# Ordering and instruction-width changes at four places of a four-block graph network on one core

### Which function is being tuned?

```python
h = relu(layernorm(x))
x = x + L0(h)      # 3 x: h = h @ Ws_self + (segment_sum(h[src], dst) / deg) @ Ws_neigh + b
h = relu(layernorm(x))
x = x + L1(h)      # 3 x: the same with relu, then rows divided by their norm
h = relu(layernorm(x))
for head in range(8):                      # L2, attention
    Wx = h @ Ws[head] + Wb[head]
    s = leaky_relu(Wx[dst] @ a_dst + Wx[src] @ a_src + a_b[head])
    out_head = segment_sum(softmax_over_dst(s)[:, None] * Wx[src], dst)
x = x + concat(out_heads)
h = relu(layernorm(x))
x = x + relu(h @ W_self.T + (segment_sum(h[src], dst) / deg) @ W_neigh.T + b)
```

### Which lines change?

It acts at four places. Start: the edge keys are computed straight from the int32 edge list; the conversion to float32, now used only by a fallback for unusual inputs, is placed behind the counting; two rounding instructions become one; and the node one-hots are 126 wide instead of 128, with two columns set to zero once. Stage 1: ScalarE's sum of the squared weights stands ahead of the mean pieces instead of behind the third. Stage 7: the first projected tile is placed ahead of the turn of tile 7, and the turns and score matmuls of the tiles are spread between the projected tiles. End: the last output tile is computed, finished and stored as two halves of 256 columns in two banks.

```diff
-            for m in range(T):
+            for m in range(T - 1):
                 sp.wait_ge(s_out, m + 1)
                 sp.dma_start(out[:, m, :], X[:, m, :]).then_inc(s_st, 16)
-            sp.wait_ge(s_st, 16 * T)
+            for half in range(2):
+                sp.wait_ge(s_out, T + half)
+                sp.dma_start(out[:, T - 1, 256 * half:256 * half + 256], X[:, T - 1, 256 * half:256 * half + 256]).then_inc(s_st, 16)
+            sp.wait_ge(s_st, 16 * (T + 1))
...
+            nc.gpsimd.memset(ringS[:, :, :, 126:128], 0.0)
...
+                    if e == 1:
+                        sum_squares(e)
                     for i in range(3 * KT):
                         high_means(e, i)
-                        if i == 2:
+                        if i == 2 and e > 1:
                             sum_squares(e)
...
-            chain.link(nc.vector.tensor_copy(eallf, eall))
...
-                to, frm = eallf[:, 0, :], eallf[:, 1, :]
+                to, frm = eall[:, 0, :], eall[:, 1, :]
                 both = [128, CH, 2]
                 link(nc.vector.tensor_scalar(kq, frm, 1.0 / P, -0.5 + 0.5 / P, ALU.mult, ALU.add))
-                link(nc.vector.tensor_scalar(kt, kq, ROUND, None, ALU.add))
-                link(nc.vector.tensor_scalar(kk, kt, -ROUND, None, ALU.add))
+                link(nc.vector.tensor_scalar(kk, kq, ROUND, -ROUND, ALU.add, ALU.add))
...
-                nodes = iota[:, 0:128].rearrange("p (m b) -> p m b", b=2).unsqueeze(1).broadcast_to([128, n, 64, 2])
-                nc.vector.tensor_tensor(ringS[:, u, 0:n, :].rearrange("p c (m b) -> p c m b", b=2), nodes,
-                                        keyS[:, a:b, :].unsqueeze(2).broadcast_to([128, n, 64, 2]), ALU.is_equal)
+                nodes = iota[:, 0:126].rearrange("p (m b) -> p m b", b=2).unsqueeze(1).broadcast_to([128, n, 63, 2])
+                nc.vector.tensor_tensor(ringS[:, u, 0:n, 0:126].rearrange("p c (m b) -> p c m b", b=2), nodes,
+                                        keyS[:, a:b, :].unsqueeze(2).broadcast_to([128, n, 63, 2]), ALU.is_equal)
...
+            link(nc.vector.tensor_copy(eallf, eall))
             dve.wait_ge(s_degc, T)
...
-                    for m in range(T):
+                    for m in range(T - 1):
                         read_tile(e, m, m % 2)
...
+                    for half, bank in enumerate((1, 0)):
+                        n, u, cols = first(e, HAS_RST) + T + half, 1, slice(256 * half, 256 * half + 256)
+                        dve.wait_ge(s_out, T - 2)
+                        dve.wait_ge(s_rst, n)
+                        nc.vector.scalar_tensor_tensor(out=Vb[0:P, u, cols], in0=rst[0:P, bank, 0:256], scalar=unscale[0:P, e:e + 1],
+                                                       in1=BB[0:P, cols], op0=ALU.mult, op1=ALU.add).then_inc(s_v, 1)
+                        dve.wait_ge(s_v, n)
+                        nc.vector.scalar_tensor_tensor(out=X[0:P, T - 1, cols], in0=Vb[0:P, u, cols], scalar=0.0, in1=X[0:P, T - 1, cols],
                                                        op0=ALU.max, op1=ALU.add).then_inc(s_out, 1)
...
+            def last_tile_in_halves():
+
+                n = first(8, HAS_RST) + T - 1
+                for half, bank in enumerate((1, 0)):
+                    cols = slice(256 * half, 256 * half + 256)
+                    pe.wait_ge(s_v, n - 1 + half)
+                    layer_products(rst[:, bank, 0:256], T - 1, (W16[:, 0, :, :, cols], W16[:, 1, :, :, cols])).then_inc(s_rst, 1)
...
-                for m in range(T - 2):
-                    score(m)
                 pe.wait_ge(s_wlo, sum(mats[:GAT_E + 1]))
+                pe.wait_ge(s_ht, 1)
                 for m in range(T):
                     if m == 1:
+                        transpose_features(T - 3, 1)
+                        for j in range(T - 3):
+                            score(j)
+                    if m == 2:
+                        score(T - 3)
                         transpose_features(T - 2, 0)
                     if m == 3:
+                        transpose_features(T - 1, 1)
                         score(T - 2)
-                        transpose_features(T - 1, 1)
...
+                    if e == 8 and m == T - 1:
+                        last_tile_in_halves()
+                        break
                     layer_tile(e, m, m % 2)
...
-                    if e == 6 and m >= 2:
+                    if e == 6 and 2 <= m < T - 1:
                         transpose_features(m - 2, m % 2)
```

More of the change, by code:

```diff
@@ L216, in gnn_kernel @@
         eallf = WV[:, 2 * CH:4 * CH].rearrange("p (s c) -> p s c", s=2)
-        kq, kt, kk, kp, kd, bands = (WV[:, CH * i:CH * i + CH] for i in range(4, 10))
+        kq, kk, kp, kd, bands = (WV[:, CH * i:CH * i + CH] for i in (4, 6, 7, 8, 9))
         keyS, keyD = (WV[:, CH * i:CH * i + CH].bitcast(F16).rearrange("p (c b) -> p c b", b=2) for i in (10, 11))
@@ L1408, in _ @@
                         nc.vector.scalar_tensor_tensor(out=X[0:P, m, :], in0=Vb[0:P, m % 2, :], scalar=0.0, in1=X[0:P, m, :],
+                                                       op0=ALU.max, op1=ALU.add).then_inc(s_out, 1)
+                    for half, bank in enumerate((1, 0)):
[6 more added lines that the diff above has]
+                        nc.vector.scalar_tensor_tensor(out=X[0:P, T - 1, cols], in0=Vb[0:P, u, cols], scalar=0.0, in1=X[0:P, T - 1, cols],
                                                        op0=ALU.max, op1=ALU.add).then_inc(s_out, 1)
```

### Where does the old version spend its time?

How to read it: one execution, slowest core, us unless ns; L and a number is a source line. 1 busy time by engine, 2 the same in 40 slices (tenths; PEclk the granted TensorE clock), 3 DMA queues, 4 the chain that set the end, 5 groups by cost and what they waited for, 6 DMA issues and landing times.

```text
span 944.3 us, 15690 instructions
## 1 busy us (share of the span) xinstructions
PE 895.2 (95%) x6269; PEld 521.0 (55%) x6269; DVE 569.2 (60%) x1100; ACT 392.2 (42%) x599; POOL 19.9 (2%) x51
## 2 busy tenths in 40 slices
PE   4789999999999999999999999999999999959998
PEld 3566444454445444544454445544578999934543
DVE  7995542255725587544344444578698689984422
ACT  7541421042114111434343434367369799544200
POOL 4000000000000000000000000021000000000000
PEclk9999999999999999999999999999999999989999
DMA  5121042201080222121302220100010111073011
GB/s 215 34 57 35 2 135 56 56 1 45 1 203 11 90 45 56 24 101 44 59 11 100 45 57 13 44 1 1 3 55 29 56 44 42 2 151 65 12 45 56
DMA packets 81442, 49.66 MB, mean 53 GB/s; under 512 B 74960, under 2 KB 74960, under 8 KB 79312
## 3 DMA queue, kind: packets, MB, share of 16 engines
q1 hardware_dynamic: 80208, 43.37, 17.4%
q10 hardware_dynamic: 1152, 5.12, 1.6%
HBM read 27.46 MB, written 2.66 MB: 32 GB/s over the span
## 4 chain that ended last, share of the span: by engine, by line
PE 76%; DVE 13%; ACT 8%; issue 2%; POOL 1%; DMA 0%; DVEq 0%; ACTq 0%
PE ps L1631 36%; PE ps L1491 27%; PE ps L1745 7%; PE ps L1736 5%; DVE AH L934 3%; DVE HN L931 2%; DVE WV L831 1%; ACT HN L519 1%; ACT HT L657 1%; POOL HN L498 1%; ACT WV L544 1%; ACT HT L514 1%; ACT HT L572 1%; DVE HN L907 1%; ACT WV L542 1%
## 5 line engine op out<-in xcount | busy, mean ns | idle before, releaser
L1491 PE MATMUL ps<-AT,HN 125*128 125x417 bf16 (+1 forms) x1680 | 307.3, 343 | 12.6 <-DVE HN L1322 10.4
L1491 PEld LDWEIGHTS ps<-AT,HN 125*128 125x128 f16 (+1 forms) x1680 | 163.6, 99 | 150.1 <-DVE HN L1322 12.1
L1631 PE MATMUL ps<-WV,HN 128*128 128x512 f16 x840 | 192.7, 379 | 0.6 <-DVE HN L1007 0.6
L1631 PE MATMUL ps<-WV,HT 128*128 128x512 f16 x840 | 192.7, 379 | 0.3 <-DVE WV L1049 0.3
L1631 PEld LDWEIGHTS ps<-WV,HN 128*128 128x128 f16 x840 | 82.2, 98 | 99.9 <-DVE HN L1007 1.1
L1631 PEld LDWEIGHTS ps<-WV,HT 128*128 128x128 f16 x840 | 81.8, 98 | 97.3 <-DVE WV L1049 0.7
L620 ACT CAST HN<-WV 128x417 f16<-128x417 f32 (+1 forms) x84 | 45.3, 540 | 173.4 <-DVE WV L1000 173.4
L831 DVE SCALAR_TENSOR_TENSOR WV<-ps,unscale,BB 125x512 f32<-125x512 f32 x70 | 52.5, 750 | 104.5 <-PE ps L1631 101.6
L1007 DVE TENSOR_TENSOR HN<-WV,HN 128x417 f16<-128x417 f32 (+1 forms) x84 | 49.9, 595 | 71.6 <-ACT HN L620 71.6
L1000 DVE TENSOR_TENSOR WV<-ps,INV 128x417 f32<-128x417 f32 (+1 forms) x84 | 49.5, 589 | 55.8 <-PE ps L1491 55.6
L1465 PE MATMUL ps<-AH,HN 128*128 128x260 bf16 (+22 forms) x468 | 46.2, 246 | 12.0 <-DVE AH L934 12.0
(11 more groups left out here) (232 smaller groups left out, 873.1 us busy)
## 6 DMA issues: line engine op xcount, KB each, us to landing
RW<-weights SPq DMA_DIRECT2D x16, 1024.0 KB, 6.5
HN<-score_rows ACTq DMA_DIRECT2D x8, 625.0 KB, 4.1
X<-x SPq DMA_DIRECT2D x5, 512.0 KB, 6.5
out<-X SPq DMA_DIRECT2D x10, 256.0 KB, 2.0
BB<-biases SPq DMA_DIRECT2D x7, 256.0 KB, 3.6
HT<-HN SPq DMA_TRANSPOSE x70, 2.7
WV<-edges SPq DMA_DIRECT2D x1, 313.0 KB, 2.9
iota<-biases SPq DMA_DIRECT2D x1, 256.0 KB, 7.8
```

The costliest lines, as they stand in the source:

```text
L1491: ins = nc.tensor.matmul(out_ap, HP[0:P, k, w, bass.ds(128 * f, 128)], counts[0:P, k, lo:hi], start=(start and w == 0), stop=(stop and w = ...
L1631: ins = nc.tensor.matmul(out_ap, node_columns(s, w, k, m), weights16[s][:, v, k, :], start=(i == 0), stop=(i == len(pairs) - 1))
```

### How long did it take before?

| what | value |
|---|---|
| time, median of 3 | 946.62 us |
| profiled execution: its time, its span | 946.42 us, 944.3 us |
| busy: PE, VectorE (DVE), ScalarE (ACT) | 895.2 us, 569.2 us, 392.2 us |
| TensorE granted clock, mean | 0.992 |
| chain that ended last: PE, DVE, ACT | 76%, 13%, 8% |
| PE in the sums of stage 1, timeline | 40 matmuls in 7.24 us from 97.17 us, then 1.77 us idle, then 102 matmuls in 19.85 us from 106.46 us |
| stage 6's last layer matmuls on PE | start 656.36 us, 2.75 us |
| chain: 260-column matmuls of line 1736 | 320 in 36.47 us |
| last instruction before the output transfer | line 1408, VectorE, from 941.17 us, 0.69 us |
| output transfers, issue to landing | 2.0 us median for 256 KB |

### What was expected?

The chain that ended last was taken to run through all four changed places, so gains add: 0.9 + 0.4 + 4.5 + 2.4 + 0.6 = 8.8 us. Less a little for new waits, the forecast was 938.2 us, between 936.2 and 941.0.

### What happened to the run time?

The edit saved 0.78% of the run time.

The changed kernel took 940.00 us (median of 6 runs, 938.74 to 941.69). The kernel before, run beside it, took 947.82 us (6 runs, 944.71 to 949.92). The ratio is 0.9922, 95% interval 0.9904 to 0.9940: faster by 7.8 us. The forecast was 938.2 us, range 936.2 to 941.0. The profiled execution took 938.74 us; its span is 936.9 us, against 944.3 us before. Of the 31 runs of the kernel before that stand beside experiments 1 to 4, one ran in a slow state, 1342.98 us at a mean clock of 0.656, and is in no ratio.

A forecast was written before the change was run, and what follows sets the result against it.

The forecast's parts named there:

- the 0.4 us taken off for new waits: Whole kernel: after summing the gains to 8.8 us, the forecast took off "a little" for new waits.
- Gains at four places add up: Whole kernel: at each changed place the chain that ended last runs through what is moved, so gains sum to 8.8 us.
- Stage 1, predicted 4.5 us: Stage 1: squared weights hold ScalarE 3.89 + 0.61 us on the chain; placed ahead, they give 4.5 us.
- TensorE idled 1.77 us and its next 102 matmuls were stretched; it can follow: Stage 1: with the squares moved ahead, TensorE can follow almost all the way, so 4.5 us are gained.
- Projection, predicted 2.4 us: Stage 7: first projection fills TensorE's 1.80 and 1.37 us waits; tiles 8 and 9 take back 0.8, leaving 2.4 us.
- Everything behind shifts as a whole: Behind stage 7's projection: all shifts with the 2.4 us gain, since VectorE's tables follow TensorE.
- Start, predicted 0.9 + 0.4 us: Counting: conversion and one rounding instruction leave VectorE's path, 0.9 us; narrower one-hots save 0.4 us over 24 instructions.
- End, predicted 0.6 us: Last tile: half-width vector instructions save 0.7 us, more matmuls cost 0.2, a smaller transfer gives a little back: 0.6 us.
- The way to slower: Counting: non-contiguous one-hots leave VectorE's quick rate, taking twice their time, about 24 us; end near 962 us; slower 0.02.

The follow-up runs named there:

- experiments 1 to 4: The kernel before with, in turn: squares ahead alone, ratio 0.9995; projection order alone, 0.9990; squares cut in three, 0.9990; start and end alone, 0.9991.

### Why was the prediction right, and where its terms missed?

The main cause of the gain: two of the four edits take waits out of the chain that sets the end, while hardly any work goes. Layer 1's weight squares stood between the mean pieces on ScalarE; moved to where ScalarE idled, they make stage 1, from its first mean piece to the matmul that waits for the last one, 3.2 us shorter (32.82 to 29.65 us), and with that edit alone the kernel took 944.79 us against 947.85 us (ratio 0.9969, 0.9950 to 0.9987). The first projection, placed ahead of the turn of tile 7, fills TensorE's waits for GpSimd and ScalarE; the stretch up to the attention is 2.4 us shorter, and with that edit alone the kernel took 944.85 us (ratio 0.9972, 0.9957 to 0.9988). Both together took 5.9 us off (ratio 0.9938, 0.9920 to 0.9955). Beside the profile before, the start gives 1.0 us and the end 0.8 us. The sum of the profile is 7.4 us, and the measured 7.8 and, repeated, 7.1 us agree with it.

The forecast was 938.2 us, 8.4 us below the 946.62 us then known; the time was 940.00 us, 7.8 us below the kernel beside it, and the forecast range ended at 941.0 us. The sum of the forecast gains was 8.8 us where the profile gives 7.4: too much by 1.3 us for stage 1 and by 0.3 us for the start, too little by 0.2 us for the end. That the number still lay in the range is in part the width of the range, and in part the 0.4 us taken off for new waits, for which no row stood.

- **"Gains at four places add up": right for the two inner parts, open for the start.** Eight further profiled runs, with one, two or all of the parts or with the squares cut in three, show for stage 1 and for the projection the same change of the stretch to within 0.1 us, wherever the clock held. In the measured times the two parts alone, 2.9 and 2.7 us, add to the 5.9 us of both; a first set of ten runs of each, on another chip, had shown only 0.3 and 0.9 us. The start has no such fixed worth. The first mean piece comes at 96.15 to 96.19 us in the three profiled runs with the new start. With the old start it comes at 97.15 us in the profile before, at 98.48 to 98.97 us in the three other runs with the squares in the middle, and at 96.48 to 97.58 us in the three with the squares ahead. So the new start gave 1.0 to 2.8 us with the squares in the middle and 0.3 to 1.4 us with the squares ahead, and these differences go with falls of TensorE's clock; the forecast rested on one profile, which could not show them. In the measured times no run shows the start and the end clear of noise (ratio 0.9991, 0.9977 to 1.0005, with these two alone).
- **Stage 1, predicted 4.5 us: the place right, the size wrong, measured 3.2 us.** The step that failed is taking the squares' own 3.89 + 0.61 us as the gain. VectorE and ScalarE pass the mean pieces back and forth, one copy every 1.70 us, and ScalarE idles 1.16 us in each step anyway. The squares first filled such a gap, and only what stuck out delayed the next copy: it started at 106.04 us, 4.86 us behind the last one instead of 1.70, which is 3.16 us late. Cutting the same squares in three, so that they meet three gaps, made the delay 1.3 us and the stretch 30.92 us, with no work removed.
- **"TensorE idled 1.77 us and its next 102 matmuls were stretched; it can follow": TensorE follows, but what stretched them was the clock.** With the change the idle time is gone and the 102 matmuls take 18.18 us in place of 19.85 us. With only the start and the end changed, and the squares still in the middle, TensorE idled the same 1.77 us and the 102 matmuls took 18.20 us, as its clock was granted in full there; in the profile before it stood near 0.50 for 3 us from 106.5 us. The stretch was 32.80 and 32.82 us, so neither the clock nor the stretched matmuls set it. With the change, TensorE's wait for the low weights is 0.82 us in place of 0.26 us; it costs nothing, since the matmul that sets the stage's end waits for the last mean piece.
- **Projection, predicted 2.4 us: right, and by the right account.** TensorE's waits of 1.80 us for GpSimd and 1.37 us for ScalarE went, and a new one of 0.87 us came ahead of the turn of tile 8, where 0.8 us were forecast, because VectorE's chain for tile 8 did not move: its low part starts 10.1 us behind the start of stage 6's last layer matmuls in both profiles (656.36 to 666.46 us before, 652.12 to 662.21 us after).
- **"Everything behind shifts as a whole": right.** From the first attention matmul to the last pair of vector instructions it is 247.94 us before and 247.97 us after.
- **Start, predicted 0.9 + 0.4 us: a little high.** The first one-hot starts 0.85 us sooner. The counting is 0.28 us shorter, not 0.4: what held the other 0.1 us was not looked into. Another 0.14 us was lost between the last one-hot and the first mean piece, where 36 matmuls took 8.21 us in place of 7.93 us. The conversion behind the last one-hot ends at 83.0 us, 1.75 us before VectorE's next instruction, and costs nothing.
- **End, predicted 0.6 us: measured 0.8 us, with each term off.** The last pair of vector instructions takes 0.94 us in place of 1.47 us, 0.5 us less where 0.7 were forecast; the transfer and the end take 2.14 us in place of 2.44 us, 0.3 us less where a little was forecast. The 48 matmuls of 256 columns took 5.52 us up to the vector instruction, against 5.47 us for 24 of 512: the forecast charge of 0.2 us for them was too large.
- **The way to slower did not come.** The 126-wide one-hots keep VectorE's rate: 1.20 us for 2,016 elements, 1.23 us for 2,048. The Trainium skill, "VectorE: DVE Perf Modes", section "What auto-detection actually checks", says that the engine takes a double rate if every tensor is 16-bit with step plus or minus one. These rows agree: the elements that are written keep that step, and the rate held though two columns in 128 are skipped.

### What carries over to other kernels?

Work that one engine of a ping-pong pair does in the middle of the exchange costs its own length less the gap that the engine has in each step; read the distance between two neighbouring instructions of the exchange, with and without it, instead of adding up durations. If it can't be moved away, cut it into pieces that fit the gaps. When an in-order engine stalls ahead of work that is already ready, put that work first, and then look which later inputs now come too late: here they took 0.87 of 3.2 us back, and the row of the producer told it beforehand. And a gain of 3 us in 940 can be missing from the median of ten runs: with the squares alone the first ten gave 0.3 us and the next twelve 2.9 us, while the stretch in the profile was 29.64 and 29.66 us.

### What did the runs show of the hardware?

**TensorE's clock falls at different places in identical kernels, and one fall costs as much as one of these edits.** Two executions of the same changed kernel. The chain of the profiled run whose span is 936.9 us:

```profile
849.72 10.78 PE ps L1505 x60
```

The chain of the changed kernel's second profiled run, on another chip:

```profile
850.71 13.74 PE ps L1505 x60
```

The stretches of 5 us of the second run (length, busy time and instructions of PE, PEld, DVE, ACT and POOL, then granted clock, DMA share and GB/s):

```profile
845.00:850.00 5.00, 2.59 (x13) 1.00 (x12) 0.89 (x2) 0.80 (x2) 0.00 (x0) 0.99 1.13 147
850.00:855.00 5.00, 4.29 (x13) 1.92 (x14) 3.12 (x6) 1.99 (x4) 0.00 (x0) 0.50 0.25 75
855.00:860.00 5.00, 5.00 (x25) 2.52 (x24) 1.44 (x3) 3.86 (x5) 0.00 (x0) 0.82 0.00 0
```

The same stretches of the first:

```profile
845.00:850.00 5.00, 2.76 (x15) 1.21 (x15) 1.36 (x3) 0.99 (x3) 0.00 (x0) 1.00 1.04 175
850.00:855.00 5.00, 5.00 (x30) 2.72 (x29) 3.28 (x6) 2.68 (x4) 0.00 (x0) 1.00 0.14 49
```

After 5 us in which TensorE was busy for 2.59 us, its granted clock was 0.50, that is 1.2 GHz, in one run; after 2.76 us it stayed at 1.00, 2.4 GHz, in the other. The same 60 matmuls took 13.74 us and 10.78 us, 3.0 us of the 3.9 us by which the second run's span is longer (940.8 against 936.9). A fall to 0.66 stood in the 5 us from 855 us in three other profiled runs too, one with the start and end edits alone, one with the squares alone and one with the projection alone. In these the stretch from the first attention matmul to the last pair of vector instructions took 250.24, 249.94 and 249.98 us, in place of 247.94 us in the profile before.

Thirty runs of the kernel before on one chip spread from 944.74 to 950.3 us. Falls of 2 to 3 us are of a size to make such a spread and to hide a gain of 2 to 3 us in ten runs, but that they do is not shown: two of these runs took 945.04 us at a mean clock of 0.989 and 948.76 us at 0.992. The Trainium skill, "TensorE: Matmul & The Clock Gate", section "What's actually happening", says of the rise from the low to the high clock that its moment is run-variable, since it depends on where a free-running window stands when the matmuls start. What varied here is the place of a fall.

**A pattern that stays open.** With the 128-wide one-hots, six of seven profiled runs show a clock of 0.66 to 0.69 in the 5 us from 25 us, and a counting of 77.4 to 78.2 us; only the run profiled before the change does not, with 76.5 us. The three with the new start show 76.25 us and no such fall. Whether the new start avoids it, or three draws happened so, was not tried.

A second one stands behind the counting. With the squares alone, and with the projection alone, the 36 matmuls ahead of the first mean piece:

```profile
88.32 6.53 PE L1493 MATMUL ps<-AT,HN 125*128 125x417 bf16 x36
```

```profile
88.03 8.21 PE L1491 MATMUL ps<-AT,HN 125*128 125x417 bf16 x36
```

All three profiled runs with the squares ahead and the old start show 6.53 us, at a granted clock of 1.00. The other seven show 7.86 to 8.21 us and a clock that stood near 0.50 for about 3 us there, the two of the whole change among them. That is the 1.6 us by which the stretch from the last one-hot to the first mean piece is shorter in those three (11.8 against 13.4 us). Why the clock held in those three was not tried, and whether the measured times of the squares alone hold this gain too is open.

**Squaring with a sum** cost ScalarE 1.91 us for 128x2048 float32 and another 0.18 us to read the accumulator. **An int32 operand cost VectorE nothing to speak of** in place of float32: 0.32 us against 0.33 us for the first key instruction, 0.59 us against 0.57 us for the last that reads the edges.
